# Reordering the first group of an attention and mixture kernel, and moving its operands in SBUF

## The edit

VectorE's moments of group 0 wait for each gathered sequence by itself, on four semaphores instead of two. VectorE computes the constants of `lam` before the projection weights, and splits tile 0 after the second half's moments instead of before the first half's. It turns the first half's probabilities ahead of the second half's query norms. GpSimd's first two splits become one, which waits for the second half's shift; every later split moves by one place. ScalarE takes the values of the first half ahead of the second half's turned input, and rounds some tiles later. TensorE's first `fill` has 15 transposes instead of 18. In SBUF the weights, `x_hi`, `x_lo`, `g_*`, `acc` and `part` are allocated after the small tensors, behind a gap of 312 floats a partition.

```diff
+    GAP = 312
-        w1_raw = sb("w1_raw", [P, E, HID])
...
-        x_lo = sb("x_lo", [P, N], f32r)
...
         leaf_t = sb("leaf_t", [E * GB, S])
-        leaf_bc = sb("leaf_bc", [P, E, N])
+        sb("gap_to_2k", [P, GAP])
+        w1_raw = sb("w1_raw", [P, E, HID])
...
+        x_lo = sb("x_lo", [P, N], f32r)
         g_full = sb("g_full", [P, 2, UT * N])
...
         part = sb("part", [P, 2, N])
+        leaf_bc = sb("leaf_bc", [P, E, N])
-        gathered_half = [sem("gathered_half0"), sem("gathered_half1")]
+        gathered_seq = [sem(f"gathered_seq{b}") for b in range(GB)]
 # GpSimd
-                    gather(b, gathered_half[c.turn - 1])
+                    gather(b, gathered_seq[b])
             inverse_deviation(0, first)
             gather(GB, gathered_group[0])
             inverse_deviation(0, second)
             for b in range(GB + 1, 2 * GB):
                 gather(b, gathered_group[0])
-            weights_low((2, 3))
+            pool.wait_ge(shift_ready, second.turn)
+            weights_low((2,))
             inverse_deviation(1, first)
             pool.wait_ge(ln_done[1], first.turn)
-            weights_low((4,))
+            weights_low((3,))
             inverse_deviation(1, second)
             pool.wait_ge(ln_done[1], second.turn)
-            weights_low((5,))
+            weights_low((4,))
-            later_tiles = {0: (6,), 1: (7,), 2: (8,), 3: (9,), 4: (10,), 5: (11,), 6: (12,), 7: (13,), 8: (14,), 9: (15,)}
+            later_tiles = {0: (5,), 1: (6,), 2: (7,), 3: (8,), 4: (9,), 5: (10,), 6: (11,), 7: (12, 13), 8: (14,), 9: (15,)}
 # ScalarE
             query_squares(*first.pairs[0])
+            values(*first.pairs[0])
             turned(second)
-            values(*first.pairs[0])
...
-            weights_high(range(2, 4))
+            weights_high((2,))
             softmax(second)
             nc.scalar.activation(warm[:, :], lam[:, 1:2], ACT.Gelu)
-            weights_high(range(4, 7))
+            weights_high(range(3, 5))
             input_high(first)
-            weights_high((7,))
+            weights_high(range(5, 7))
             act.wait_ge(small_ready, 1)
             expert_input(first)
-            weights_high(range(8, 10))
+            weights_high((7,))
             input_high(second)
+            weights_high((8,))
             expert_input(second)
...
-            later_tiles = {1: (10,), 2: (11,)}
+            later_tiles = {0: (9,), 1: (10,), 2: (11,)}
 # VectorE
                 for b in range(c.b0, c.b0 + c.nb):
+                    if k == 0 and c.group == 0:
+                        dve.wait_ge(gathered_seq[b], 16)
                     last = dve.bn_stats(stats[k][:, b, :], row_of(c, b))
...
             first, second = HALVES
-            weights_low(0)
             moments(0, first)
             normalize(0, first)
             moments(0, second)
+            weights_low(0)
             queries(first)
             normalize(0, second)
             query_norms(first)
             shifts(first)
             queries(second)
+            probs_turned(first)
             query_norms(second)
-            probs_turned(first)
             shifts(second)
 # TensorE
-            fill(18)
+            fill(15)
```

More of the change, by code:

```diff
@@ L108, in bass_lm_tower_kernel @@
         x_t = sb("x_t", [P, N])
-        x_hi = sb("x_hi", [P, N], f32r)
-        x_lo = sb("x_lo", [P, N], f32r)
         z = sb("z", [P, GB, NODES])
@@ L116, in bass_lm_tower_kernel @@
         leaf_t = sb("leaf_t", [E * GB, S])
-        leaf_bc = sb("leaf_bc", [P, E, N])
+        sb("gap_to_2k", [P, GAP])
+        w1_raw = sb("w1_raw", [P, E, HID])
+        w2_raw = sb("w2_raw", [P, E, KT, D])
+        w1_hi = sb("w1_hi", [P, E, HID], f32r)
+        w1_lo = sb("w1_lo", [P, E, HID], f32r)
+        w2_hi = sb("w2_hi", [P, E, KT, D], f32r)
+        w2_lo = sb("w2_lo", [P, E, KT, D], f32r)
+        x_hi = sb("x_hi", [P, N], f32r)
+        x_lo = sb("x_lo", [P, N], f32r)
         g_full = sb("g_full", [P, 2, UT * N])
@@ L313, in _ @@
             sp.dma_start(rb_bc[:, :], rb.rearrange("(a n) -> a n", a=1).to_broadcast([P, NODES])).then_inc(bias_in, 16)
-            for i in range(2):
-                sp.wait_ge(gathered_half[i], 16 * GB // 2)
+            for b in range(GB):
+                sp.wait_ge(gathered_seq[b], 16)
             for t in range(2, 2 * E):
@@ L569, in moments @@
             def moments(k, c):
[L570 to L575, removed]
+                if k == 1:
                     dve.wait_ge(h_ready, c.turn)
+                elif c.group > 0:
+                    dve.wait_ge(gathered_group[c.group - 1], 16 * GB)
                 for b in range(c.b0, c.b0 + c.nb):
+                    if k == 0 and c.group == 0:
+                        dve.wait_ge(gathered_seq[b], 16)
                     last = dve.bn_stats(stats[k][:, b, :], row_of(c, b))
@@ L697, in weights_high @@
                     dve.tensor_copy(hi_tile(t), raw_tile(t)).then_inc(w_hi_dve, 1)
[L699 to L705, removed]
-            weights_low(0)
-            moments(0, first)
             dve.wait_ge(lam_exp, 1)
@@ L715, in _ @@
             dve.tensor_scalar(lam[:, 4:5], lam[:, 5:6], -1.0, None, ALU.mult).then_inc(lam_step, 1)
+            dve.wait_ge(rows_turned, 1)
+            wt = hid[1][:, 0:2 * HD + D]
+            dve.tensor_scalar(wkqv_t[:, 0:HD], wt[:, 0:HD], -2.0, None, ALU.mult)
+            dve.tensor_copy(wkqv_t[:, HD:], wt[:, HD:]).then_inc(proj_ready, 1)
+            dve.tensor_copy(small_t[:, :], hid[1][:, 2 * P:2 * P + ROWS]).then_inc(small_ready, 1)
+            first, second = HALVES
+            moments(0, first)
             normalize(0, first)
             moments(0, second)
+            weights_low(0)
             queries(first)
```

## What the kernel has to compute

```python
h = take(tok_w, x)                              # 16 x 128 x 128
n = layernorm(h)
Q, K, V = n @ Wq.T, n @ Wk.T, n @ Wv.T          # head width 64, 64, 128
dist = maximum(|Q|^2 + |K|^2 - 2 Q K^T, 0)
lam = maximum(exp(log_lambda), 0.001)
h = h + softmax(-dist / (2 lam^2)) @ V
n = layernorm(h)
leaf = product over 3 levels of sigmoid(n @ rw.T + rb) or 1 - it      # 8 leaves
y_e = gelu(n @ w1[e] + b1[e]) @ w2[e] + b2[e]   # 8 experts, hidden 512
out = h + sum_e leaf_e * y_e
```

## Baseline

| what | value |
|---|---|
| time, median of 3 runs | 236.47 us (236.32 to 236.49) |
| profiled execution, its own time | 236.39 us |
| its span in the trace | 234.6 us, mean granted TensorE clock 0.996 |
| TensorE matmul busy | 219.6 us (94%), 1020 instructions |
| VectorE busy | 173.9 us (74%) |
| ScalarE busy | 170.0 us (72%) |
| GpSimd busy | 92.2 us (39%) |
| shares of the chain that ended last | TensorE 76%, VectorE 12%, ScalarE 5% |

### Its profile

One profiled execution on the slowest core, in us unless ns is written; L12 is line 12 of the kernel. 1 busy time (PEld: TensorE's weight loads), 2 busy tenths in 40 slices (PEclk: granted clock), 3 DMA queues, 4 the chain that ended last, 5 costly groups with the idle time before them and its releaser, 6 DMA issues.

```text
span 234.6 us, 3012 instructions
## 1 busy us (share of the span) xinstructions
PE 219.6 (94%) x1020; PEld 173.5 (74%) x1020; DVE 173.9 (74%) x315; ACT 170.0 (72%) x255; POOL 92.2 (39%) x74
## 2 busy tenths in 40 slices
PE   0987899999999989999999989999999999999992
PEld 0765776788778867888778867888778888888881
DVE  2758689999796797666496797666497776888684
ACT  2278789779587778779587778779587788677850
POOL 4667508378688260213088260213052220222222
PEclk9999999999999999999999999999999999999998
DMA  2499009000001009200001009200000009200001
GB/s 44 128 296 341 29 27 334 1 3 0 0 0 34 14 3 302 101 4 1 0 1 34 14 3 298 104 3 0 0 0 0 4 13 329 64 0 3 0 0 45
DMA packets 11261, 15.11 MB, mean 64 GB/s; under 512 B 1311, under 2 KB 7918, under 8 KB 11246
## 3 DMA queue, kind: packets, MB, share of 16 engines
q1 hardware_dynamic: 10558, 13.87, 18.7%
q0 software_dynamic: 512, 1.05, 1.7%
q10 hardware_dynamic: 176, 0.01, 0.0%
HBM read 13.81 MB, written 1.11 MB: 64 GB/s over the span
## 4 chain that ended last, share of the span: by engine, by line
PE 76%; DVE 12%; ACT 5%; issue 2%; POOL 1%; SPq 1%; DMA 1%; ACTq 0%; POOLq 0%
PE hid L890 11%; PE hid L895 11%; PE hid L891 11%; PE y L930 10%; PE y L931 10%; PE y L935 10%; PE y L925 4%; DVE g_lo L672 4%; ACT g_full L489 2%; PE pa L848 1%; PE pa L839 1%; ACT g_hi L496 1%; DMA w_raw<-in_L_ffn_w_dram 1%; PE pa L863 1%; PE pa L823 1%
## 5 line engine op out<-in xcount | busy, mean ns | idle before, releaser
L489 ACT ACTIVATE g_full<-hid,small_t 128x512 f32<-128x512 f32 x116 | 78.7, 687 | 33.9 <-PE hid L895 32.3
L672 DVE TENSOR_TENSOR g_lo<-g_full,g_hi 128x1024 fp32r<-128x1024 f32 x58 | 81.3, 1404 | 23.4 <-ACT g_hi L496 22.8
L376 POOL TENSOR_TENSOR acc<-acc,part 128x512 f32<-128x512 f32 x27 | 38.1, 1412 | 98.2 <-DVE part L682 98.2
L890 PE MATMUL hid<-x_hi,w_hi 128*128 128x512 f32 (+1 forms) x132 | 54.9, 417 | 0.9 <-ACT x_hi L469 0.9
L891 PE MATMUL hid<-x_hi,w_lo 128*128 128x512 f32 (+1 forms) x132 | 50.9, 387 | 0.0
L895 PE MATMUL hid<-x_lo,w_hi 128*128 128x512 f32 (+1 forms) x132 | 50.9, 389 | 0.0
L930 PE MATMUL y<-g_hi,w_hi 128*128 128x512 f32 x116 | 47.2, 406 | 0.2 <-DVE acc L682 0.2
L931 PE MATMUL y<-g_hi,w_lo 128*128 128x512 f32 x116 | 45.9, 396 | 0.0
L496 ACT ACTIVATE g_hi<-g_full 128x1024 fp32r<-128x1024 f32 x41 | 43.4, 1060 | 1.3
L935 PE MATMUL y<-g_lo,w_hi 128*128 128x512 f32 x116 | 36.5, 396 | 0.0
L890 PEld LDWEIGHTS hid<-x_hi,w_hi 128*128 128x128 f32 x132 | 24.9, 189 | 7.5 <-issue 2.1
(11 more groups left out here) (120 smaller groups left out, 207.4 us busy)
## 6 DMA issues: line engine op xcount, KB each, us to landing
leaf_bc<-leaf_scratch SPq DMA_DIRECT2D x16, 512.0 KB, 5.5
w_raw<-in_L_ffn_w_dram SPq DMA_DIRECT2D x16, 256.0 KB, 6.0
out_dram<-h SPq DMA_DIRECT2D x3, 256.0 KB, 5.6
h<-in_L_tok_w_dram,ids_cols POOLq DMA_INDIRECT x16, 3.3
out_dram<-h SPq DMA_DIRECT2D x2, 128.0 KB, 1.8
wv_rows<-in_L_attn_Wv_dram SPq DMA_DIRECT2D x1, 64.0 KB
leaf_scratch<-leaf_t SPq DMA_DIRECT2D x4, 16.0 KB, 1.4
wkq_rows<-in_L_attn_Wk_dram SPq DMA_DIRECT2D x1, 32.0 KB
```

The source lines that it names most:

```text
L376: nc.gpsimd.tensor_tensor(acc[:, :], acc[:, :], part[:, e % 2, :], ALU.add).then_inc(added, 1)
L489: last = nc.scalar.activation(to[:, t * N:(t + 1) * N], hid[u % 2][:, t * N:(t + 1) * N], ACT.Gelu, bias=b1_t(e, kp * UT + t))
L672: dve.tensor_tensor(g_lo[:, u % HS, :], g_full[:, u % 2, :], g_hi[:, u % HS, :].bitcast(f32), ALU.subtract).then_inc(g_lo_done, 1)
L890: mm(dst, w_hi, x_hi[:, toks], start=True, stop=False)
```

## Forecast, written ahead of the run

The prediction took TensorE as the bound from about 44 us on, almost without a break. Opening gains of 0.8 + 0.8 + 0.1 less 0.1 us gave 1.6 us, nothing from addresses: 234.9 us, range 233.4 to 235.8.

## Measured

The edit saved 1.2% of the run time.

The changed kernel takes 233.29 us (median of 4 runs, 233.12 to 234.14), against 236.44 us before, or 3.15 us less; the ratio of the means is 0.9875, 95% interval 0.9863 to 0.9887. The profiled execution took 233.39 us.

What follows compares the result with a forecast made beforehand.

Steps and rivals of the forecast that it cites:

- the shift: Opening, second half: VectorE's shift, 1.02 us beside GpSimd's two splits, 0.22 us without; holding the splits gives 0.8 us.
- the 1.6 us forecast: Sum for the opening: 0.8 + 0.8 + 0.1 - 0.1 = 1.6 us.
- the low end of the range: Whole kernel: 233.4 us, which allows for some gain by the addresses.
- nothing from the addresses: TensorE's split-operand matmuls: rounded operands at different offsets have a like pace, 0.23 us, so alignment gives nothing.
- The prediction's own way to a slower kernel: Experts' 720 matmuls: equal offsets cost 3 ns each, 2.2 us; opening saves only 0.8 us; 237.9 us; slower chance 0.09.
- the first 0.8 us: Opening, first half: with VectorE's split out of the path, GpSimd's power starts near 8.65 us, not 9.45: 0.8 us earlier.
- Turning the probabilities earlier: Opening: turned probabilities ahead of the norms, which waited 0.83 us, start the first attention earlier; perhaps 0.1 us.
- nothing was lost on the way: From about 44 us on, waits lie on TensorE almost without a break, so the opening's saving should reach the end.
- The shorter filling: Opening, TensorE: less filling may leave it at its lower clock a little longer; 0.1 us given back.

## Afterwards

### Why the prediction was half right

**The main cause.** The kernel became 3.15 us faster, from 236.44 to 233.29 us, for two reasons that add up. With the new SBUF addresses alone it took 234.52 us, 1.93 us less; with the new order alone 235.30 us, 1.15 us less. The order works in the opening, mainly by one short VectorE instruction, the shift of the second half, which takes 0.22 us instead of 1.02 us. The addresses work through TensorE: the starts of the experts' 720 float32r matmuls of 512 columns follow each other at 0.2285 us on the mean (the pace) instead of 0.2317 us. What counts is that the weights and the moving operands (`x_*`, `g_*`) start at the same offset within 2 KB, not which offset it is; whether a step smaller than 2 KB would do was not tried. Before, the weights lay 64 bytes past a multiple of 2 KB, `x_*` 1664 and `g_*` 800; after, all lie at 0. With all of them 32 or 64 bytes further on, the pace stayed at 0.2286 and 0.2283 us; with 736 bytes put between weights and moving operands the matmuls were 0.2329 us apart and the kernel took 235.79 us; with the old sequence of tensors and two small gaps that bring all to one offset it took 233.08 us.

**Direction and size.** The forecast was 234.9 us, faster, with a range from 233.4 to 235.8 us. The direction held; 233.29 us lies just below the range, at twice the forecast gain. That it lies so near is partly luck: the new order brought 1.15 us of the 1.6 us forecast for it, and most of the gain came from a term that was put at nothing, though the low end of the range allowed for some of it.

**The step that failed: nothing from the addresses.** The prediction argued that the rounded operands already lay at different offsets and had the same pace, so offsets do not matter. This compared moving operands with one another (1664 and 800 bytes past 2 KB) and left out the weights, at 64. Both lay away from the weights, so both were slow. Nor was their pace the same: it was read as 0.23 us with two decimals, while the starts in the trace of before are 0.2303 us apart in the experts' first product (`x_*`, 1600 bytes from the weights) and 0.2330 us in the second (`g_*`, 736 bytes). With 736 bytes for both, they were 0.2330 and 0.2334 us; with one offset for all, 0.2285 and 0.2282 us. Three thousandths of a microsecond on each of 720 matmuls make over 2 us. The prediction's own way to a slower kernel named that size, 3 ns a matmul at equal offsets, with the wrong sign. A float32 matmul takes 0.43 us for 512 columns and a float32r one took 0.232 us, more than the half, 0.215 us: that gap of 0.017 us was in the trace and was left unexplained. The addresses took 0.003 us of it; the rest is still unexplained. The Trainium skill, "SBUF — State Buffer", in its section "A bandwidth-pool intuition that's wrong (but worth ruling out)", lists a second independent read port for TensorE's weight loads. In these runs the time is not independent of how the two operands lie to each other: a gap between them, and nothing else, moves an expert unit from 2.72 to 2.80 us. Whether it is the reads that meet was not shown.

**The term that was mis-sized: the first 0.8 us.** The prediction took VectorE's split of a weight tile out of the path to the first moments and expected the power of GpSimd 0.8 us earlier. It came 0.06 us earlier, at 9.39 us. The split had filled a wait that was there anyway: the second gather of the half, issued at 5.06 us, was used at 8.52 us, 3.46 us later. The prediction counted only the time until GpSimd had issued its gathers, not until they land. The page before gave a median of 3.3 us from issue to landing; with it the second gather, issued at 5.16 us there, would have been set at about 8.5 us.

**The term that was right: the shift.** The shift of the second half takes 0.22 us instead of 1.02 us once GpSimd's split waits for it, 0.80 us as forecast. Before, it started 0.27 us into the first of two splits, and ended at 18.93 us, 0.02 us after that split, which ran from 17.64 to 18.91 us. With the old order and the new addresses it was the same: the split ended at 19.18 us and the shift at 19.20 us. The Trainium skill, "SBUF — State Buffer", section "SBUF: two separate sides", calls the port pair that VectorE and GpSimd share an exclusive lock, held for a whole instruction, which a VectorE operation with two SBUF inputs needs against a GpSimd operation that reads SBUF. The trace agrees: the shift reads two SBUF operands and waited out one GpSimd instruction.

**Turning the probabilities earlier: 0.1 us forecast, about 0.28 us found.** The minimum before the shift starts at 17.18 us instead of 17.46 us. This is read from the two traces and was not tried alone. The lead at the shift, 1.07 us, was 1.12 us at the first expert's accumulation, so nothing was lost on the way, as forecast; the order alone brought 1.15 us at the end.

**The shorter filling: 0.1 us given back was forecast, but it is none or about 1.1 us.** With 15 filling transposes TensorE idles 1.32 us ahead of the first normalized transposes in the profiled run. That cost nothing there. But in two of the six kernels profiled with 15 transposes TensorE stayed at the lower of its two clock levels until 14.1 and 14.8 us, where the other four profiles have the higher one from 9.0 to 10.2 us on, and these two executions took about 1.1 us longer. The forecast named what can happen, a longer stay at the lower clock, and had its price wrong in both cases. That the three missing transposes bring it about was not shown.

### What to carry to other kernels

When matmuls follow each other at a little more than the pace that their columns explain, look at the addresses of stationary and moving operands together, and try one common offset: here two gaps of 448 and 864 bytes a partition were worth 2.2 us. Multiply a difference in the third decimal by the number of matmuls before calling it nothing. Work moved out of a path helps only if the path did not wait for something else at the same place; look for that something else, here a gather, first.

### What the runs showed of the hardware that was not expected

The pace is not one number even at the same offset. After, the mean distance of float32r matmuls is 0.229 us in each 50 us from 35 to 185 us, where attention's matmuls lie between the units, and 0.227 us from 185 us on, in the last group. Before, it is 0.2315 to 0.2317 us and 0.232 us. Whether the offsets of the attention's operands play a part was not tried.

The opening has two lengths with 15 filling transposes, and the clock of TensorE makes the difference. TensorE's timeline of the changed kernel:

```profile
6.35 3.13 PE L953 MATMUL hid<-ident 128*128 128x128 f32 x15
10.81 0.44 PE L828 MATMUL pa<-ident,xn 128*128 128x128 f32 x2 [1.32 <-DVE xn L595]
11.08 0.60 PE L953 MATMUL hid<-ident 128*128 128x128 f32 x4
11.72 0.70 PE L835 MATMUL pa<-xn_t,wkqv_t 128*128 128x256 f32 x2
```

The same instructions in the kernel with all operands 64 bytes further on:

```profile
6.28 3.46 PE L953 MATMUL hid<-ident 128*128 128x128 f32 x15
10.64 0.69 PE L828 MATMUL pa<-ident,xn 128*128 128x128 f32 x2 [0.90 <-DVE xn L595]
11.12 1.06 PE L953 MATMUL hid<-ident 128*128 128x128 f32 x4
11.97 1.06 PE L835 MATMUL pa<-xn_t,wkqv_t 128*128 128x256 f32 x2
```

The first row of each is the filling. In the second kernel the rows behind it run at about half the pace, and its first expert's accumulation comes at 43.69 instead of 42.58 us. In the first, the filling transposes start 0.213 us apart up to 8.96 us and 0.109 us from 9.10 us on: the clock rose from the lower of its two levels, 1.2 GHz, to the higher, 2.4 GHz, while the filling was still running. In the second, all filling transposes are 0.213 us apart, TensorE then idles, goes on with transposes 0.213 us apart, and comes to 0.11 us only at 14.88 us. The trace's record of the full granted clock agrees: it begins at 9.01 us in the first and at 14.78 us in the second. The page's clock row reads 9 in both, because it counts the time ahead of that record as full clock; here the distances have to be read.

The kernel with operands pulled apart shows the same slow stretch, with the full clock from 14.08 us. In the other six profiles, two of them with 18 transposes, it begins between 9.01 and 10.67 us. Of the single times, 9 of 32 over the six kernels with 15 transposes lie about 1 us or more above the rest of their kernel, these two executions among them; with 18 transposes it is one of the 25 that ran beside them, 237.77 us for the kernel before. That all of them have this cause was not shown, why the clock rose late was not either, and 18 transposes with the new order were not tried.
